# Long rows for the first inputs and weights, masks loaded in the main program, and the FFN's first norms over two attention blocks

### What is the reference?

```python
q, k, v = (einsum(resid, W_Q), einsum(resid, W_K), einsum(resid, W_V))
probs = softmax(where(causal_mask, -1e6, q @ k / sqrt(64)))
x = layernorm(resid + (probs @ v) @ W_out + b_out)
def _layer(x, wqkv, qs, ksc, wo, lg, lb, w1, b1, w2, b2):
    q, k, v = split(shift_token(x) @ wqkv, 3)
    q, k = rotary_xpos(l2norm(q) * qs, l2norm(k) * ksc)
    x = x + local_attention(q, k, v) @ wo
    h = layernorm(shift_token(x)) * lg + lb
    a, g = split(h @ w1 + b1, 2)
    return x + (a * gelu(g)) @ w2 + b2
x = layernorm(x + layers(x))        # DEPTH = 2
```

### What was edited?

- The transposed input and wq, wk lie in DRAM so that each partition reads one long row; the tiles in mem_a follow that order.
- The masks' loads and the zero columns move from a program block of their own into the main one; TensorE waits for the masks there. SyncE's residual rows and bias are loaded after the last part of wq has landed.
- The FFN's first eight norms are planned from step 3 of the last block but one, four steps apart, where they were two steps apart in the last. Their tiles lie in mem_b (two buffers, there were three), their result (hn) and the normed copy (hb) in memory of their own; loads of tiles 2 to 7 are put between SyncE's other work.

```diff
--- before.py
+++ after.py
@@ -118,8 +118,8 @@
         return sems[-1]
 
 
-    wq_s = mem["A"][:, 0:8192].rearrange("p (c n) -> p c n", c=NC)
-    wk_s = mem["A"][:, 8192:12288].rearrange("p (c n) -> p c n", c=NC)
+    wq_s = mem["A"][:, 0:8192].rearrange("p (i c n) -> p i c n", i=8, c=NC)
+    wk_s = mem["A"][:, 8192:12288].rearrange("p (i c n) -> p i c n", i=4, c=NC)
     wv_s = mem["A"][:, 12288:16384].rearrange("p (c n) -> p c n", c=NC)
     xT = mem["B"][:, :].rearrange("p (i c n) -> p i c n", i=2, c=NC)
     zt = mem["C"][:, :].rearrange("p (i c n) -> p i c n", i=2, c=8)
@@ -198,22 +198,21 @@
         def load_x(b):
             if b >= 2:
                 g.wait_ge(f_done, unit_done("Q", b - 2, 7))
-            g.dma_start(xT[:, b % 2, :, :], dr["residT"][:, b * 512:(b + 1) * 512]
-                        .rearrange("(c p) j -> p c j", p=128)).then_inc(x_in[b % 2], 16)
+            g.dma_start(xT[:, b % 2, :, :], dr["residT"][b, :, :, :]).then_inc(x_in[b % 2], 16)
 
         def add_bias(b, i):
             g.wait_ge(xr_in[i], 16 * (b + 1))
             g.tensor_tensor(y[:, i, :], y[:, i, :], bo_s[:, :], ALU.add).then_inc(res_set, 1)
 
         load_x(0)
-        g.dma_start(wk_s[:, :, 0:128], dr["wk"][:, :, 0:128]).then_inc(wk_in[0], 16)
-        g.dma_start(wq_s[:, :, 0:256], dr["wq"][:, :, 0:256]).then_inc(wq_in[0], 16)
+        g.dma_start(wk_s[:, 0, :, :], dr["wk"][:, 0, :, :]).then_inc(wk_in[0], 16)
+        g.dma_start(wq_s[:, 0:2, :, :], dr["wq"][:, 0:2, :, :]).then_inc(wq_in[0], 16)
         g.memset(ones[:, :], 1.0).then_inc(ones_set, 1)
         g.dma_start(wv_s[:, :, :], dr["wv"]).then_inc(wv_in, 16)
-        g.dma_start(wk_s[:, :, 128:512], dr["wk"][:, :, 128:512]).then_inc(wk_in[1], 16)
-        g.dma_start(wq_s[:, :, 256:512], dr["wq"][:, :, 256:512]).then_inc(wq_in[1], 16)
+        g.dma_start(wk_s[:, 1:4, :, :], dr["wk"][:, 1:4, :, :]).then_inc(wk_in[1], 16)
+        g.dma_start(wq_s[:, 2:4, :, :], dr["wq"][:, 2:4, :, :]).then_inc(wq_in[1], 16)
         load_x(1)
-        g.dma_start(wq_s[:, :, 512:D], dr["wq"][:, :, 512:D]).then_inc(wq_in[2], 16)
+        g.dma_start(wq_s[:, 4:8, :, :], dr["wq"][:, 4:8, :, :]).then_inc(wq_in[2], 16)
         for c in range(0, NC, 2):
             g.dma_start(wo_s[:, c:c + 2, :], dr["wo"][:, c:c + 2, :]).then_inc(wo_in, 16)
         g.wait_ge(bo_in, 16)
...
@@ -229,6 +228,7 @@
                 after.load_weights(g)
 
     def on_sync(sy, after):
+        sy.wait_ge(wq_in[2], 16)
         sy.dma_start(bo_s[:, :], dr["bout"]).then_inc(bo_in, 16)
         for i in range(4):
             sy.dma_start(y[:, i, :], dr["resid"][i * 128:(i + 1) * 128, :]
...
-                    inst = t.matmul(out, wk_s[:, c, i * 128:(i + 1) * 128], x[:, c, :],
+                    inst = t.matmul(out, wk_s[:, i, c, :], x[:, c, :],
                                     start=(c == 0), stop=(c == NC - 1))
...
-                    inst = t.matmul(out, wq_s[:, c, i * 128:(i + 1) * 128], x[:, c, :],
+                    inst = t.matmul(out, wq_s[:, i, c, :], x[:, c, :],
...
     for i in range(8):
-        parts.setdefault(start[NQB - 1] + 2 * i + 3, []).append((("H", 0, i), 0, 1))
+        parts.setdefault(start[NQB - 2] + 4 * i + 6, []).append((("H", 0, i), 0, 1))
...
@@ -684,10 +684,10 @@
     wo_s = mem["A"][:, 12288:16384].rearrange("p (c n) -> p c n", c=4)
     xs = mem["B"][:, :].rearrange("p (i c n) -> p i c n", i=2, c=NC)
     t1 = mem["C"][:, :].bitcast(F32).rearrange("p (m n) -> p m n", m=8)
+    tabs = sb("tabs", [128, 2, 4, 512], F32)
     sc = sb("sc", [128, 4], F32)
     sel = sb("sel", [128, 8, 128], BF16)
     selb = sb("selb", [128, 8, 128], BF16)
-    tabs = sb("tabs", [128, 2, 4, 512], F32)
     qf = sb("qf", [128, 4, 512], F32)
     sh = sb("sh", [128, 2, 512], F32)
     sq = sb("sq", [128, 8, 512], BF16)
...
-    first_h = start[NQB - 1]
+    first_h = start[NQB - 2] + 3
...
@@ -822,23 +822,32 @@
         for i in range(4):
             load_res(0, i)
         for tb in range(NQB):
-            if tb == NQB - 1:
-                sy.wait_ge(f_out, out_of("IB", tb, 7))
-                sy.wait_ge(f_done, unit_done("V", tb, 3))
+            if tb == NQB - 2:
+                sy.wait_ge(rot_done, 8 * (tb + 1))
+                sy.wait_ge(f_done, max(unit_done("V", tb, 3), unit_done("QK", tb, 7)))
                 for i in range(4):
                     sy.wait_ge(x_out[i], 32)
                 after.load_first(sy)
             if tb + 2 < NQB:
                 load_x(sy, tb + 2)
                 load_tab(tb + 2)
+            if tb >= NQB - 2:
+                for n in ((2, 3), (6, 7))[tb - NQB + 2]:
+                    after.load_h(sy, n)
             if tb >= 1:
                 for i in range(4):
                     t0 = 1 + (4 * (tb - 1) + i) * 128
+                    if tb == NQB - 2 and i in (1, 2):
+                        after.load_h(sy, 3 + i)
                     sy.wait_ge(f_out, out_of("W", tb - 1, 2 * i + 1))
                     sy.dma_start(x_out_d[t0:t0 + 128, :], xr[:, i, :]).then_inc(x_out[i], 16)
             if tb >= 1:
                 for i in range(4):
                     load_res(tb, i)
+            if tb == NQB - 1:
+                sy.wait_ge(f_out, out_of("IB", tb, 7))
+                for n in range(2):
+                    after.load_y(sy, n)
         for i in range(4):
             t0 = 1 + (4 * (NQB - 1) + i) * 128
             sy.wait_ge(f_out, out_of("W", NQB - 1, 2 * i + 1))
...
@@ -1018,8 +1027,8 @@
             for pi in range(4 * NQB):
                 if pair_last[pi] + 3 == it:
                     den(pi)
-            if first_h <= it < first_h + 16 and (it - first_h) % 2 == 0:
-                after.rstd(s, (it - first_h) // 2)
+            if first_h <= it < first_h + 32 and (it - first_h) % 4 == 0:
+                after.rstd(s, (it - first_h) // 4)
 
     def on_vector(v, before, after):
         def unit_out(kind, tb, i):
...
@@ -1104,11 +1113,11 @@
             for pi in range(4 * NQB):
                 if pair_last[pi] + 4 == it:
                     z_scale(pi)
-            if first_h <= it < first_h + 16:
-                if (it - first_h) % 2 == 0:
-                    after.stats(v, (it - first_h) // 2)
-                else:
-                    after.norm(v, (it - first_h) // 2, ph)
+            if first_h <= it < first_h + 32:
+                if (it - first_h) % 4 == 0:
+                    after.stats(v, (it - first_h) // 4)
+                elif (it - first_h) % 4 == 1:
+                    after.norm(v, (it - first_h) // 4, ph)
             for u in units.get(it, []):
                 unit_out(*u)
             for pi in range(4 * NQB):
...
 NW = 12
-NH = 3
+NH = 2
 NY = 4
 
 
...
         xs = mem["A"][:, 14336:16384].rearrange("p (i c n) -> p i c n", i=2, c=NC)
-    hn = mem["B"][:, :].rearrange("p (c n) -> p c n", c=NC)
-    h_s = mem["C"][:, 0:6144].bitcast(F32).rearrange("p (i n) -> p i n", i=NH)
-    hb = mem["C"][:, 6144:8192].rearrange("p (i n) -> p i n", i=2)
+    h_s = mem["B"][:, 0:4096].bitcast(F32).rearrange("p (i n) -> p i n", i=NH)
+    hb = sb("hb", [128, 2, D], BF16)
     b1c, gb, hst, hmv, yst, ymv = mem["small"]
     b2r = sb("b2r", [128, D], F32)
     y = sb("y", [128, NY, D], F32)
     glu = sb("glu", [128, 4, 512], F32)
     w2_s = sb("w2", [128, NJ, D], BF16)
     h2 = sb("h2", [128, NJ, TB], BF16)
+    hn = sb("hn", [128, NC, TB], BF16)
     ps_s, ps_z, ps_t = ps8
     ps = [ps_s[0][:, 0, :], ps_s[0][:, 1, :], ps_s[1][:, 0, :], ps_s[1][:, 1, :],
           ps_z[0][:, :], ps_z[1][:, :]]
...
@@ -1346,10 +1355,6 @@
         sy.dma_start(gb[:, :, :], dr["gb"]).then_inc(con_in, 16)
         sy.dma_start(b1c[:, :, :], dr["b1"]).then_inc(con_in, 16)
         sy.dma_start(b2r[:, :], dr["b2"]).then_inc(con_in, 16)
-        for n in range(NH, NT):
-            load_h(sy, n)
-        for n in range(2):
-            load_y(sy, n)
 
     def on_sync(sy, before, after_w1):
         def store_y(n):
...
@@ -1736,31 +1742,30 @@
         boot = en(nc.semaphore("boot"))
         row_out = en(nc.semaphore("row_out"))
         zero_set = en(nc.semaphore("zero_set"))
-        with nc.Block() as blk:
-            @blk.vector
-            def _(v):
-                v.memset(zcol[:, :], 0.0).then_inc(zero_set, 1)
-
-            @blk.sync
-            def _(sy):
-                sy.dma_start(ident_bf[:, :], dr["ident"]).then_inc(boot, 16)
-                sy.dma_start(mk_do[:, :], dr["mask_do"]).then_inc(boot, 16)
-                sy.dma_start(mk_i[:, :, :], dr["mask_i"]).then_inc(boot, 16)
-                sy.wait_ge(zero_set, 1)
-                n_out = 0
-                for x, made in ((dr["x2"], "p20"), (dr["x4"], "p21")):
-                    if made in STAGES:
-                        sy.dma_start(x[0:1, :].rearrange("a (p j) -> (a p) j", p=32),
-                                     zcol[0:32, :].bitcast(F32)).then_inc(row_out, 16)
+
+        def zero_column(v):
```

(49 more changed lines are left out.)

### What does the profiler show before the change?

How to read it: one execution, slowest core, us unless ns; L and a number is a source line. 1 busy time by engine, 2 the same in 40 slices (tenths; PEclk the granted TensorE clock), 3 DMA queues, 4 the chain that set the end, 5 groups by cost and what they waited for, 6 DMA issues and landing times. The chain is left out here.

```text
span 4393.7 us, 77145 instructions; the slowest of 8 cores (4368.7 to 4393.7 us)
## 1 busy us (share of the span) xinstructions
PE 3970.6 (90%) x25792; PEld 1651.5 (38%) x25792; DVE 1636.0 (37%) x2581; ACT 2151.6 (49%) x3041; POOL 980.5 (22%) x855
## 2 busy tenths in 40 slices
PE   5999999999987988679999999968886799999999
PEld 2333333222223333234444444423332344444444
DVE  1432222121116566542323232236665426252623
ACT  1578899999993555432313232125564313132310
POOL 1000000000006444212111111144452123232322
PEclk9999999999998899889999999979998899999999
DMA  6121111101212232466555555432224665565542
GB/s 105 42 60 46 49 49 21 40 11 40 50 53 97 82 102 84 124 152 101 149 77 144 82 130 84 109 99 78 89 95 130 146 116 170 82 169 82 156 75 87
DMA packets 221266, 401.30 MB, mean 91 GB/s; under 512 B 53088, under 2 KB 100320, under 8 KB 220768
## 3 DMA queue, kind: packets, MB, share of 16 engines
q0 software_dynamic: 71808, 124.81, 19.5%
q1 hardware_dynamic: 149088, 271.56, 19.2%
HBM read 420.15 MB, written 100.93 MB: 119 GB/s over the span
## 5 line engine op out<-in xcount | busy, mean ns | idle before, releaser
L446 ACT ACTIVATE a_pt<-ps_s 128x1024 bf16<-128x1024 f32 (+1 forms) x1088 | 1037.2, 998 | 164.3 <-PE ps_s L377 92.4
L1436 PE MATMUL ps_s<-mem_b,mem_a 128*128 128x512 bf16 x3712 | 827.1, 381 | 5.8 <-DMA mem_a<-w 5.7
L1436 PEld LDWEIGHTS ps_s<-mem_b,mem_a 128*128 128x128 bf16 x3712 | 364.2, 98 | 447.4 <-issue 16.0
L1008 ACT ACTIVATE b_pt<-ps_s 128x1024 bf16<-128x1024 f32 (+1 forms) x304 | 305.9, 1008 | 339.7 <-PE ps_s L923 338.2
L371 PE MATMUL ps_s<-a_qt,a_kt 64*128 64x512 bf16 (+3 forms) x2304 | 418.6, 368 | 54.9 <-ACT a_pt L446 51.0
L1542 ACT ACTIVATE c_glu<-ps_s,small 128x512 f32<-128x512 f32 x224 | 153.4, 687 | 589.1 <-PE ps_s L1436 589.0
L1279 POOL DMA_DIRECT2D mem_a<-w x344 | 182.7, 535 | 1058.6 <-PE ps_s L1436 759.4
L1608 DVE SCALAR_TENSOR_TENSOR c_h<-ps_s,small,c_glu 128x512 bf16<-128x512 f32 (+1 forms) x240 | 180.3, 751 | 629.1 <-PE ps_s L1436 579.0
L1436 PE MATMUL ps_z<-mem_b,mem_a 128*128 128x512 bf16 x1792 | 406.0, 380 | 0.0
L1449 PE MATMUL ps_s<-c_w,c_h 128*128 128x512 bf16 x1760 | 386.1, 379 | 0.0
L398 PE MATMUL ps_z<-a_pt,a_vt 128*32 128x512 bf16 (+3 forms) x4608 | 328.8, 367 | 0.4
(11 more groups left out here) (126 smaller groups left out, 4571.8 us busy)
## 6 DMA issues: line engine op xcount, KB each, us to landing
mem_a<-w POOLq DMA_DIRECT2D x344, 256.0 KB, 4.7
b_xr<-x SPq DMA_DIRECT2D x64, 512.0 KB, 8.5
x<-b_xr SPq DMA_DIRECT2D x64, 512.0 KB, 2.8
mem_c<-x SPq DMA_DIRECT2D x128, 256.0 KB, 5.2
c_y<-x SPq DMA_DIRECT2D x64, 512.0 KB, 5.0
a_y<-resid SPq DMA_DIRECT2D x32, 512.0 KB, 8.0
x<-a_y SPq DMA_DIRECT2D x32, 512.0 KB, 2.9
mem_b<-xT SPq DMA_DIRECT2D x32, 512.0 KB, 9.0
```

The lines of the kernel that those rows point to most:

```text
L446: s.activation(pt[:, it % 4, :, lo:512], ps_s[it % 2][:, :, lo:512], AF.Exp, scale=0.125).then_inc(e_done, 1)
L1008: s.activation(pt[:, it % 4, :, lo:512], ps_s[it % 2][:, :, lo:512], AF.Exp, scale=8.0).then_inc(e_done, 1)
L1436: inst = t.matmul(ps[n % 6][:, :], w1_s[:, w % NW, c, :], hn[:, c, h * 512:(h + 1) * 512], start=(c == 0), stop=(c == NC - 1))
```

### What were the times without the change?

| | us |
|---|---|
| time, median of 3 runs | 4384.45 |
| the profiled execution: its time, its span | 4395.27, 4393.7 |
| TensorE busy | 3970.6 (90%) |
| ScalarE, VectorE, GpSimd busy | 2151.6, 1636.0, 980.5 |
| slices 1 and 2 (of 40): TensorE busy, tenths | 5, 9 |
| slices 31 and 32: TensorE busy, tenths | 6, 8 |
| the three mask loads: issue to landing | 1.9 to 2.8 |

### What was predicted before the run?

Where the change acts, the kernel was taken to be bound by data not yet landed, not by an engine. 24 us at the start plus 70 us from the norms (35 a layer) made 94 us, so 4290 us, range 4255 to 4340.

### What happened to the run time?

Run time went down by 1.7%.

The kernel after takes 4313.64 us (median of four runs) against 4386.39 us for the kernel before: 73 us less, ratio 0.983 (95% interval 0.981 to 0.986). In some executions the cores of one die, or of both, ran at a lower granted clock and took longer; ratios, and times of single runs, are from the other executions, and where three tiles are loaded early the stages are read on cores 0 to 3 alone. The profiled execution of the kernel before is on the long side: eleven executions of it beside the experiments have means of 4371.9 to 4385.7 us (median 4376.6), three of the kernel after 4300.5 to 4305.5 us, again some 73 us less.

The account below looks back on a forecast made before the run.

Parts of the forecast that it names:

- the two parts: Earlier loads at the start, 24 us, and FFN norms moved out of each layer's last attention block, 70 us for two layers.
- the cost of a load that SyncE issues late: Last attention block: VectorE waits 20.74 us for the FFN's first residual tile, its load issued behind stores and residual loads.
- The start: 24 us expected: Kernel start: load issue moves from 12.8 to about 1 us, TensorE starts near 13 us instead of 37.00, 24 us less.
- the landing: Start: the loads K needs, 1.25 MB, take 8.6 us at 147 GB/s, plus some 3 us on the way.
- the first loads bound by their bytes: Start: 1.25 MB takes 8.6 us at 147 GB/s, once 2.5 MB of residual rows and bias stand behind it.
- The last block: 47 us less expected: Last attention block of a layer: from 97 us to 50 us without the first wait and with four norms.
- The guess of 50 us: Last attention block's length without the first wait and with four norms; ScalarE's 36.54 us in the block before is its floor.
- The block before it: 12 us more expected: Last block but one takes in four norms: late first tile and PSUM bank held at each turn, in all 12 us more.
- The first tile was not 5 us late: Last block but one: the first tile was forecast some 5 us late, within the block's 12 us more.
- Two residual buffers in place of three: FFN residual tiles: two buffers cost nothing, since each load has more than a tile of matmuls to land in.
- the two of the norms' part: Last attention block 47 us less, the block before it 12 us more; net 35 us a layer, 70 for two.

Follow-up runs that it names:

- the start's part alone: Kernel before with long rows, masks in the main program and residual rows behind the weights, nothing of the norms' part; 4370.1 and 4371.7 us.

### Why the prediction came out right, and what was off

It gave 4290 us with a range of 4255 to 4340; the kernel takes 4313.64 us. The direction, the two parts and their places were right; 94 us were summed where 73 were measured.

**The main cause is the end of the wait for the FFN's first tiles.** Before, VectorE stood 23 us in the last attention block of each layer for a residual tile, and the engines behind it stood too. Four kernels with eight norms in that block (the kernel before, the same with the start's part alone, and two with two and with three tiles loaded early) had waits of 23, 22 to 23, 13 to 14, and 6 to 9 us, and a last block of 91, 90 to 91, 80 to 81 and 74 to 76 us: 67 to 68 us plus the wait each time. After the change there is no wait of over 1.1 us. That is 2 x 23 = 46 us of the 73.

The prediction had this wait as the cost of a load that SyncE issues late, behind stores and residual loads. That is 8 of the 23 us; the other 15 are the time from the load's issue to its landing, in a stretch in which residual rows in front of it and FFN weights on GpSimd's queue are being moved too, where the same loads elsewhere land in 2.7 us (the DMA view's median for six of them in the kernel after). With two tiles loaded early the third tile's load was issued before VectorE stood for it, and VectorE still stood 13.46 us. So the early place helps twice: the load is issued well ahead, and for most of the eight tiles outside that stretch. The Trainium skill's page "DMA: Bandwidth & Descriptors", section "Anatomy of one DMA — SWDGE (gpsimd) path", says that DMA engines do not wait on semaphores and that any wait is done by the issuing sequencer before the dispatch. The trace of the kernel before agrees, on SyncE's queue: SyncE stood 7.6 us for its own stores ahead of the residual loads, and the tile's load, issued behind them at 3375.86 us, came 8.4 us after VectorE had begun to stand.

**The spreading itself gives little, as far as an estimate tells.** Four norms fewer take the last block from 67.5 us (the line above carried on to no wait; no kernel had eight norms there and no wait) to 48.5 us, 19 us; four norms more take the block before it from 62.6 to 77.8 us, 15 us. Net 4 us a layer. Its worth is that the early place gives the loads time.

**The start: 24 us expected, 23.6 us measured at the first scores, and partly by luck.** The 24 us were forecast for the first matmul, from 37 to near 13 us. In the mean of the cores the first matmul came 19.6 us earlier (35.5 to 15.9), and the first matmul of the outer attention's scores 23.6 us earlier (62.6 to 39.0). The 4.0 us between are not in the prediction: TensorE's wait for the second weight, wq, fell from 4.3 to 1.2 us, and the groups of eight projection matmuls before the scores lost 0.8 us less to the slower pace of 3.57 us for 1.89. The term that was too small is the landing: 8.6 us of bytes (1.25 MB at 147 GB/s is 8.5) and 3 us on the way were counted, and on the slowest core TensorE had its first weights 14.1 us after the first issue. At the end of the outer attention the gain was 23.8 us, so it carried through as forecast. With this part alone the time fell by 17 us, from about 4388 to 4371 us, and the mean of the cores by some 22 us.

Also off is the reason for what the barrier does not explain: the prediction held the first loads bound by their bytes, with the residual rows in front of them as what cost the rest. Putting those rows back beside the weights delayed the first scores by 3.0 us only; laying the input and weights out in short rows again delayed them by 8.2 us. The first issue came 11.25 us earlier, as forecast. 11.25 + 8.2 + 3.0 = 22.5 us; the barrier was not put back alone.

**The last block: 47 us less expected, 42.3 measured.** The guess of 50 us for it without wait and with four norms was good (48.5); what it was taken from was not: the 97 us ran from 3364 us up to ScalarE's first work for the FFN at 3461 us, while the block itself, ScalarE's first exponential of it to its last, took 88 us on that core and 91 in the mean.

**The block before it: 12 us more expected, 15 measured,** and only in part for the reason given. The first tile was not 5 us late: no core waited for it. With the copies out of the PSUM bank made short (one instruction a tile in place of eight) it took 73.3 us in place of 77.8, so the long copies, which hold the bank, cost 4.5 us; how much of that is the hold, and how much the work that they take from ScalarE and VectorE, is not shown. In the rest TensorE is busy for longer at a lower granted clock (60.40 us at 0.93 against 53.97 us at 1.00 a block earlier, 2.4 us of the difference the transposes themselves), and ScalarE stands 5.9 us for VectorE's statistics on that core; these were seen and not taken apart.

**Two residual buffers in place of three** cost nothing that is seen, as forecast: layer 2's FFN takes 928.6 us with two buffers, and 928.7 us in the kernel with three buffers and two tiles loaded early.

So the terms that were mis-sized are the two of the norms' part, 35 us a layer against 27 (42.3 - 15.2), 16 us of the 94; the FFN of layer 2 is 2.3 us longer. The sum in the traces is then 23.6 + 2 x 27 - 2 = 76 us. The mean of the cores' spans fell by 78 us between the two profiled executions, and by some 73 us when more executions are taken, as the time did.

### What carries over to other kernels?

Where an in-order queue issues both stores and prefetches, a prefetch is as late as the waits in front of it, however free its buffer is: look for the consumer's wait and read what the queue did just before the load. Then read when the load was issued and when it landed: here 15 of 23 us came after the issue, in a stretch full of other transfers, and the wait ended only where each load was issued well ahead of its need. Take the wait away for all tiles that the stretch will need, since freeing only the first tile moves the wait to the next. Work that is moved into a block that TensorE fills can cost there nearly what it saves where it was (here 15 us for an estimated 19); move it for the time that it gives the loads, and count it as a cost.

### What did the runs show of the hardware?

- The wait for a tile costs its own length. In eight pairs of wait and block length, with waits from 6.2 to 23.1 us, the rest was 66.6 to 68.2 us.
- A load's time to landing depends on what is moved beside it. Loads of 256 KB on SyncE's queue landed in 2.7 us (median of six) in the middle of a block, and in 11.3 and 14.2 us (medians of six, two kernels) behind residual rows on the same queue and beside FFN weights on GpSimd's.
- The length of rows costs beyond the first transfer: with short rows the first matmul came 2.9 us later and the first scores 8.2 us later (means of the cores), 3.8 us of it the wait for wq and 1.4 us groups at a slower pace. On the slowest core the granted clock was 0.83 in the mean of a wait of 6.03 us for wq and 0.50 (1.2 of 2.4 GHz) behind it, and two groups of eight matmuls took 3.57 us each there; at a granted clock of 1.00 the next took 1.89.
- Two queues share the DMA engines: 2.5 MB on SyncE's queue beside the weights on GpSimd's delayed the first matmul by 1.5 us. The Trainium skill's page "DMA: Bandwidth & Descriptors", section "Queues, rings and completion order", says that each engine takes turns between the queues that have work; the trace agrees in so far as the weights were slowed and not stopped.
- Small transfers were slowed far more than the weights. In the first 130 us after the change, on the slowest core, the sixteen zero-column stores landed a median of 30.9 us after their issue, and mask_i after 11.0 us, beside the weights; before, with nothing beside them, 1.5 and 2.8 us. mask_i was there at 13 us, 2.7 us before the first matmul, so it cost nothing here:

```profile
mk_i<-mask_i SPq DMA_DIRECT2D x1, 64.0 KB, 11.0
...
xT<-zcol SPq DMA_DIRECT2D x16, 16.0 KB, 30.9
```
